# When the fourth expert's weights are fetched in the last expert layer of a vision tower

### What is the reference?

```python
def _L3_ffn_ref(x, router_w, w1, w2):
    B, T, D, FF, E, TOP_K = (4, 512, 256, 1024, 8, 2)
    ...
    logits = xf @ router_w.T
    topv, topi = jax.lax.top_k(logits, k)
    topw = jax.nn.softmax(topv.astype(jnp.float32), axis=-1).astype(x.dtype)
    ...
    perm = xf[rev]
    chunks = perm.reshape(e, n * k // e, d)
    h = jax.nn.gelu(jnp.einsum('ecd,edf->ecf', chunks, w1), approximate=False)
    y = jnp.einsum('ecf,efd->ecd', h, w2).reshape(n * k, d)
    y = y * sw[:, None]
    out = jnp.zeros((n, d), dtype=x.dtype).at[rev].add(y)
    ...
```

### What was edited?

SyncE's program issues the fetch of expert 3 (the fourth) only once both gathers of chunk 1 (the second) have landed: `s_x[1]` is raised by 16 by each of them. Nothing else is touched; the fetches of experts 4 to 7 come behind it on the same queue, as before.

```diff
@@ -3041,6 +3041,9 @@
                             if n >= RING:
 
                                 sp.wait_ge(s_down, 2 * (n - RING + 1))
+                            elif n == 3:
+
+                                sp.wait_ge(s_x[1], 32)
                             fetch_expert(n)
                         finish(sp, range(0, TILES, 2))
                         sp.wait_ge(s_out, 16 * TILES)
```

### What did one profiled run look like?

The page is one execution under the profiler, slowest core; times in us unless marked ns, Lnnn a source line. Parts: engine busy times, 40 slices in busy tenths (PEclk is TensorE's granted clock), DMA queues, the critical chain, the costliest instruction groups (busy, mean ns, idle before and its releaser), DMA issues. The chain is left out here.

```text
span 715.4 us, 18333 instructions
## 1 busy us (share of the span) xinstructions
PE 641.0 (90%) x6965; PEld 470.9 (66%) x6965; DVE 411.6 (58%) x1066; ACT 240.9 (34%) x576; POOL 274.7 (38%) x313
## 2 busy tenths in 40 slices
PE   7998898799998888889998989889999889699997
PEld 5776688543443767854466766675336668699996
DVE  4839767776665257766715856856782674512211
ACT  2046311345555044224522522424562252111110
POOL 2448711445652121143324726511552471333221
PEclk9999999999999999989999999999999999989999
DMA  9603069644552419855531267003563136847303
GB/s 352 270 1 77 5 242 411 188 132 140 159 143 85 151 59 379 337 187 171 197 99 44 35 244 243 6 3 103 168 217 106 39 36 236 295 141 277 141 24 117
DMA packets 53210, 111.95 MB, mean 156 GB/s; under 512 B 20163, under 2 KB 33668, under 8 KB 50180
## 3 DMA queue, kind: packets, MB, share of 16 engines
q1 hardware_dynamic: 42562, 88.23, 36.1%
q0 software_dynamic: 6144, 15.21, 6.9%
q10 hardware_dynamic: 4418, 7.33, 2.8%
HBM read 96.53 MB, written 14.23 MB: 155 GB/s over the span
## 5 line engine op out<-in xcount | busy, mean ns | idle before, releaser
L287 PE MATMUL ps<-const_sb 128*128 128x128 f32 x868 | 111.8, 285 | 5.4 <-DMA const_sb<-in_consts 4.5
L287 PEld LDWEIGHTS ps<-const_sb 128*128 128x128 f32 x868 | 105.7, 199 | 9.9 <-DMA const_sb<-in_consts 4.5
L315 POOL TENSOR_TENSOR norm_r<-norm_ve,const_sb 128x2 f32<-128x2 f32 (+1 forms) x24 | 17.6, 731 | 99.1 <-DVE norm_ve L308 77.7
L2558 PE MATMUL ps<-l_room,const_sb 128*64 x104 | 49.1, 595 | 5.8 <-ACT const_sb L2646 5.8
L2558 PE MATMUL ps<-l_w,const_sb 128*32 x132 | 49.9, 515 | 4.8 <-DMA l1e_own_gu<-in_l_experts 2.6
L2558 PE MATMUL ps<-w_sb,const_sb 128*64 128x512 f32 x104 | 49.2, 595 | 0.0
L433 ACT ACTIVATE x_fm<-ps 128x256 f32<-128x256 f32 x35 | 12.3, 383 | 95.9 <-PE ps L406 95.9
L2466 POOL DMA_INDIRECT l0e_y_scratch<-row_sb,l0e_rows_u x26 | 26.5, 1020 | 40.5 <-ACT row_sb L2693 39.2
L2578 PEld LDWEIGHTS ps<-const_sb 128*128 128x128 f32 x117 | 12.3, 143 | 36.4 <-issue 22.8
L2674 ACT ACTIVATE row_sb<-ps 128x256 f32<-128x256 f32 (+1 forms) x53 | 21.5, 405 | 40.8 <-PE ps L2578 25.7
L3151 ACT ACTIVATE l_hid<-ps 128x296 f32<-128x296 f32 x32 | 13.1, 418 | 62.9 <-PE ps L3088 62.8
(11 more groups left out here) (574 smaller groups left out, 1624.0 us busy)
## 6 DMA issues: line engine op xcount, KB each, us to landing
l_w<-in_l_experts SPq DMA_DIRECT2D x1, 8704.0 KB, 26.9
l_room<-in_l_experts SPq DMA_DIRECT2D x1, 8192.0 KB, 23.8
expert_w<-in_l_experts SPq DMA_DIRECT2D x4, 2048.0 KB
l_more_w<-in_l_experts SPq DMA_DIRECT2D x4, 2048.0 KB
l1e_own_gu<-in_l_experts SPq DMA_DIRECT2D x11, 704.0 KB
w_sb<-in_l_biases SPq DMA_DIRECT2D x52, 128.0 KB
l_w<-in_l_experts SPq DMA_DIRECT2D x1, 6144.0 KB, 22.5
l2e_own_gu<-in_l_experts SPq DMA_DIRECT2D x11, 512.0 KB
```

The costliest lines, as they stand in the source:

```text
L287: pe.matmul(ps[:, bank, 0:P], ident, ident, start=True, stop=True)
L315: pool.tensor_tensor(r[:, t0:t1], ve[:, t0:t1], power, ALU.pow).then_inc(s_rstd, 1)
L2558: mm = pe.matmul(to[c * R:(c + 1) * R, :], xg_fm[:, r % 2, k, c * R:(c + 1) * R], own_gu[:, c - 1, r % 2, c0:c0 + wide] if c else whole(wh ...
```

### What were the times without the change?

| | before |
|---|---|
| time, median of 3 runs | 715.26 us (710.37 to 715.89) |
| span of the profiled execution (the table below and the rows are of it) | 715.4 us |
| TensorE matmul busy | 641.0 us, 90% |
| VectorE busy | 411.6 us, 58% |
| ScalarE busy | 240.9 us, 34% |
| GpSimd busy | 274.7 us, 38% |
| read from DRAM | 96.53 MB |
| average over the span, read and written | 155 GB/s |

### What was expected?

The prediction took TensorE to be bound, where the change acts, by a 4.52 us wait for chunk 0's second gather. Earlier landing 2.5 plus clock 1.5 gave 4.0 us, from 715.3 to 711.3 us, range 708.0 to 715.0 us.

### Did it help?

About level: a run takes 0.43% less time than it did.

Over 21 runs each the changed kernel takes 710.32 us (median, 706.10 to 723.08) and the kernel before 713.33 us (709.26 to 722.92). The ratio is 0.9957, with a 95% interval of 0.9936 to 0.9978. Of 713.33 us that is 3.1 us faster, 1.6 to 4.6 us. The runs of one kernel scatter by several microseconds, so what the change did is read from stretches of the traces.

A forecast was written before the change was run, and what follows sets the result against it.

The forecast's parts named there:

- the earlier landing of the first chunk's rows: Before chunk 0's transposes: second gather takes 2.3 to 3.0 instead of 5.19 us, so TensorE starts 2.5 us earlier.
- way to the other side: At chunk 0's gather: its own 80 short row transfers take the 5 us, nothing lands earlier; about 716 us.
- The clock's term: First up projection after the wait: 2.4 us lost to a half-speed granted clock, counted at a little over half, 1.5 us.
- one wait of 2.59 us: A TensorE wait elsewhere, followed by a mean granted clock of 0.60; used to count the clock's gain only partly.
- What was added cost nothing: Expert 3's later fetch: leaves at about 624 us, needs some 6 us, read only from about 655 us; no cost.

### Why was the prediction right, and where it was loose?

The prediction was 711.3 us, a gain of 4.0 us; measured were 710.32 us and a gain of 3.1 us (1.6 to 4.6). Part of the closeness in absolute time is chance: the prediction started from 715.3 us, and over 21 runs the kernel before takes 713.33 us.

**The main cause is the earlier landing of the first chunk's rows.** TensorE can't start on the first chunk (chunk 0) before two small gathers have brought its rows. The prediction said that the second of them was slowed by the 2,048 KB of expert weights in flight beside it, would take 2.3 to 3.0 instead of 5.19 us, and that TensorE would start 2.5 us earlier. It takes 2.51 us, and TensorE's wait shrank from 4.52 to 1.83 us. That is 2.7 of the 3.46 us by which, in the first pair of traces, the stretch from the first gather to the end of the first up projection got shorter. A second execution of each kernel had 6.10 and 2.58 us. That the weights in flight are the cause is shown by a kernel that delays the same fetch too, but only to about when the chunk numbers are known, so that it runs beside the gather. There the gather takes 5.10 us and the time is that of the kernel before (ratio 0.9998, 0.9970 to 1.0026). Where the fetch was released by the first chunk's rows alone, the next chunk's second gather ran into it and took 8.4 us, against 2.5 us with the change. The prediction's way to the other side, that the gather takes its 5 us from its own 80 short rows, is refuted by the 2.51 us for the same rows. The times alone don't separate this term from the next one: with more idle matmuls in both, the changed kernel took 708.15 us and the kernel before 709.23 us, which is no clear difference.

**The clock's term was counted as a fixed one, and it isn't.** The prediction counted 1.5 us for a granted clock that falls less, a little over half of the 2.4 us between the first up projection (6.42 us) and the next (4.03 us). In the first pair of traces the first up projection went from 6.42 to 5.94 us, and the transposes with the copy behind them took 0.3 us less, 0.8 us together. In a second execution of each kernel it took 5.85 and 4.26 us, and the sum is 1.9 us. The predicted 1.5 us lies between the two, and so few traces don't fix its mean.

At the full clock the first up projection takes 4.26 us. What the clock costs it here ranges from nothing to 2.7 us: with the fetch released by chunk 0's rows alone it took 6.95 us, at almost the same landing (2.58 us). The prediction argued from one wait of 2.59 us that was followed by a low clock. In the changed kernel's first trace that wait elsewhere lasted 2.02 us and was again followed by a clock of 0.59. But the clock doesn't only fall in such waits. In the second execution of the changed kernel it was at 0.50 (1.2 GHz) from 612 to 614 us, while idle matmuls ran. They took 4.04 instead of 2.48 us, TensorE then waited only 0.27 us for the rows, and next to nothing on the path was slowed.

That this second loss is the clock's and not the rows' is shown by the kernel before with 18 more idle matmuls: the rows land as late as ever (5.43 us), the up projection takes 4.26 us, and the ratio is 0.9926 (0.9892 to 0.9961). By its median that is more than the change gave (0.9957), though the intervals overlap, and more than the 2.2 us that this trace accounts for; the rest stays open. The Trainium skill, page "TensorE: Matmul & The Clock Gate", section "HAM oscillation — how this bites in real kernels", describes waits for DMA that let the clock fall, so that the next tile starts slow. The kernel before agrees, with a first up projection of 6.42 us after a wait of 4.52 us; the run with 6.95 us doesn't, as its clock had fallen ahead of a wait of 0.82 us.

**What was added cost nothing, as predicted.** The held-back weights (expert 3) were expected to leave at about 624 us, to need some 6 us and to be read some 30 us after they left. In the changed kernel they are issued at about 624 us and land 8.8 us later, near 633 us. Their first product starts at 650.73 us, with no idle time ahead of it. The gather that now runs beside them, the second one of the third chunk, takes 7.8 us, but its rows are read only at 637.05 us. And the fetch of expert 4 waits for the first down projection until 633.22 us anyway.

**The end of the kernel isn't the change's.** In the first pair the last products were 1.7 us slower after the change, which looked like a gain given back. In a second execution of the kernel before they took the same 6.26 us. The clock shows here too: it stood at 0.50 in the changed kernel from 706 to 708 us, and at 1.00 in the first trace of the kernel before from 708 us on.

### What carries over to other kernels?

A prefetch with slack should be held back while a small transfer that everybody waits for is under way: here 2,048 KB of weights with 17 us to spare cost a gather of 80 rows more than its own length again. Not the delay counts but what the fetch then runs beside, so tie it to the landing of the small transfers and not to a time. Count in the small transfer that is needed next: with the weights released one chunk earlier its landing took 8.4 instead of 2.5 us. Before a term of a falling clock is put into a sum, read it from more than one execution: here it cost the same product anything from nothing to 2.7 us.

### What did the runs show of the hardware?

Between 618 and 621 us of the kernel before, the software queue moved no packet beside 83 packets of weights, though a gather had been handed to it by 620.01 us, and its rows were complete only at 625.5 us, with the last packets of the weights in the window before. The same shows where the fetch was released by chunk 0's rows alone: no packet of a gather beside 58 packets of weights from 618 to 621 us, and 8.4 us to landing for a gather handed out at 616.66 us, against 2.5 us with nothing beside it. Why the gathers' packets stayed away these rows don't say.

The granted clock can fall while TensorE is busy. In the second execution of the changed kernel it stood at 0.50 (1.2 GHz) in a window in which TensorE was busy for all of the 2.00 us, after a wait of 1.0 us for `l_hits` ahead of it:

```profile
610.00:612.00 2.00, 1.48 (x20) 1.51 (x21) 1.21 (x8) 1.17 (x2) 0.00 (x0) 0.97 0.25 98
612.00:614.00 2.00, 2.00 (x11) 2.00 (x11) 1.18 (x9) 0.32 (x1) 1.27 (x2) 0.50 0.00 0
614.00:616.00 2.00, 2.00 (x13) 1.86 (x11) 0.00 (x0) 0.00 (x0) 1.57 (x2) 0.67 0.31 82
616.00:618.00 2.00, 1.00 (x9) 0.82 (x8) 0.47 (x1) 0.00 (x0) 1.52 (x2) 1.00 0.24 73
```

The wait of 1.0 us is there in the first execution as well, where the clock stays at 1.00 until 622 us; why it falls behind it in one and not in the other these rows don't say.
